# A graph-attention encoder: the one-hot of the ratings made by ScalarE, and VectorE inputs moved from SBUF to PSUM

**Profiler page.** How to read it: one execution, slowest core, us unless ns; L and a number is a source line. 1 busy time by engine, 2 the same in 40 slices (tenths; PEclk the granted TensorE clock), 3 DMA queues, 4 the chain that set the end, 5 groups by cost and what they waited for, 6 DMA issues and landing times. The chain is left out here.

```text
span 2576.1 us, 50705 instructions
## 1 busy us (share of the span) xinstructions
PE 2430.4 (94%) x9987; PEld 1503.4 (58%) x9987; DVE 2097.9 (81%) x3634; ACT 1437.8 (56%) x2402; POOL 1918.2 (74%) x2022
## 2 busy tenths in 40 slices
PE   5999999999999999999999999999999999999997
PEld 3656566565665555656566565656565665565664
DVE  4878788787888878878788787888887888787887
ACT  2655565555555555555565555655555555555554
POOL 7777777777777777777777777777777777777772
PEclk9999999999999999999999999999999999999998
DMA  3222222222222222222222222222222222222220
GB/s 97 61 61 62 61 56 61 61 61 60 56 61 61 60 60 62 56 60 61 60 61 58 59 61 60 60 62 56 60 62 59 61 57 61 61 61 60 61 57 24
DMA packets 116803, 154.48 MB, mean 60 GB/s; under 512 B 65831, under 2 KB 79086, under 8 KB 116494
## 3 DMA queue, kind: packets, MB, share of 16 engines
q0 software_dynamic: 64576, 132.38, 19.6%
q1 hardware_dynamic: 46094, 18.96, 4.1%
q10 hardware_dynamic: 5952, 1.54, 0.3%
HBM read 150.60 MB, written 2.10 MB: 59 GB/s over the span
## 5 line engine op out<-in xcount | busy, mean ns | idle before, releaser
L401 POOL DMA_INDIRECT gathered<-in_item_emb,idx x2017 | 1916.9, 950 | 615.6 <-issue 604.9
L637 DVE SCALAR_TENSOR_TENSOR a_lo<-ps_a,a_hi 128x512 fp32r<-128x512 f32 x512 | 351.4, 686 | 279.5 <-ACT a_hi L486 277.1
L474 ACT ACTIVATE x_hi<-ps_l 128x512 fp32r<-128x512 f32 x512 | 303.9, 594 | 489.1 <-PE ps_l L790 487.2
L788 PE MATMUL ps_l<-e,w_f 128*128 128x512 f32 x1024 | 543.9, 614 | 10.0 <-DVE x_lo L622 7.4
L820 PE MATMUL ps_a<-x,wa_f 128*128 128x512 f32 x1024 | 523.4, 592 | 2.1 <-DVE a_lo L637 2.1
L480 ACT ACTIVATE x<-ps_l,b_col 128x512 f32<-128x512 f32 x512 | 350.7, 685 | 235.4 <-PE ps_l L714 225.6
L606 DVE COPY e<-ps_t 128x512 f32<-128x512 f32 x512 | 349.5, 683 | 85.4 <-PE ps_t L771 83.3
L790 PE MATMUL ps_l<-onehot,rating_st 128*128 128x512 f32 x512 | 414.6, 810 | 0.0
L622 DVE SCALAR_TENSOR_TENSOR x_lo<-ps_l,x_hi 128x512 fp32r<-128x512 f32 x512 | 350.8, 685 | 76.6 <-ACT x_hi L474 75.3
L822 PE MATMUL ps_a<-ind,user_st 128*128 128x512 f32 x512 | 408.2, 797 | 0.0
L771 PE MATMUL ps_t<-cst,gathered 128*128 128x128 f32 x2017 | 314.5, 278 | 95.8 <-DMA gathered<-in_item_emb,idx 92.4
(11 more groups left out here) (66 smaller groups left out, 2565.3 us busy)
## 6 DMA issues: line engine op xcount, KB each, us to landing
user_rows<-in_user_emb SPq DMA_DIRECT2D x3968, 0.5 KB
gathered_x<-in_item_emb ACTq DMA_DIRECT2D x2976, 0.5 KB
gathered<-in_item_emb,idx POOLq DMA_INDIRECT x2017
gathered_x<-in_item_emb SPq DMA_DIRECT2D x992, 0.5 KB
rate_raw<-in_ratings SPq DMA_DIRECT2D x128, 80.0 KB
idx<-in_edge_idx SPq DMA_DIRECT2D x128, 8.0 KB
x<-in_node_of_edge SPq DMA_DIRECT2D x1, 2048.0 KB, 13.6
out_rows_dram<-out_rows SPq DMA_DIRECT2D x32, 64.0 KB
```

Of the source, the lines that this page charges most:

```text
L401: return nc.gpsimd.indirect_dma_start(out=dst, out_offset=None, in_=table, in_offset=bass.IndirectOffsetOnAxis(ap=index, axis=0))
L637: nc.vector.scalar_tensor_tensor(a1_lo[:, k, :], ps_a1[:], 0.0, a1_hi[:, k, :], ALU.max, ALU.subtract).then_inc(s_a1_lo, 1)
L788: nc.tensor.matmul(ps_l1[:], w1_f[:, 0, :], e[:, t % 2, :], start=True, stop=False)
```

**Old kernel.**

- time, median of 3 runs: 2575.14 us (2574.53 to 2577.07)
- profiled execution, its own time: 2577.94 us
- its span in the trace: 2576.1 us
- PE (TensorE matmul) busy: 2430.4 us, 94%
- DVE (VectorE) busy: 2097.9 us, 81%
- ACT (ScalarE) busy: 1437.8 us, 56%
- POOL (GpSimd) busy: 1918.2 us, 74%
- one-hot, L570 on DVE: x128, median 682 ns
- granted TensorE clock: 0.986

**Task.**

```python
e = item_emb[uv_adjacency]            # 4096 x 64 rows of 128
r = rating_emb[ratings]               # 5 rows of 128
p = user_emb[nodes]
x = relu(concatenate([e, r], axis=-1) @ w1 + b1)
x = relu(x @ w2 + b2)
pb = broadcast_to(p[:, None, :], x.shape)
a = relu(concatenate([x, pb], axis=-1) @ wa1 + ba1)
a = relu(a @ wa2 + ba2)
logits = (a @ wa3 + ba3)[..., 0]
attn = softmax(logits, axis=-1)
return einsum('nk,nkd->nd', attn, x)
```

**Modification.** The one-hot is no longer one VectorE comparison of the ratings with the row's number k, but two ACTIVATEs on ScalarE, |k - r| and then relu(1 - that). VectorE's user instructions keep the sum with the bias in PSUM, where its input was, and read it from there; `den_w` reads its mask from a copy in PSUM; and `den_w`, `rden` and `user_split` stand at other places in VectorE's program.

```diff
--- before.py
+++ after.py
@@ -58,7 +58,7 @@
 
 R_PT, R_PCOPY, R_PW, R_PX = 12, 12, 13, 14
 R_USER0, R_USER1 = 15, 4
-R_ONEHOT = 2
+R_ONEHOTS = (2, 6, 10, 14)
 R_DEN_W, R_DEN_T, R_RDEN, R_OUT = 6, 7, 8, 11
 
 H_MAX, H_EXP = 0, 1
@@ -156,6 +156,7 @@
         ind_f = x2[:, 0:HT, :]
         a2 = sb("a2", [P, A2_SLOTS, TILE])
         rate_raw = sb("rate_raw", [P, GQ, TILE], I32)
+        apart = sb("apart", [P, TILE])
         onehot = sb("onehot", [P, 2, TILE], F32R)
         idx = sb("idx", [P, GQ, QT * CPT], I32)
         nidx = sb("nidx", [P, 1], I32)
@@ -167,7 +168,6 @@
 
         user_rows0, user_rows = sb("user_rows0", [P, D]), sb("user_rows", [P, D])
         user_T = sb("user_T", [P, GT, 2, NPT])
-        user_x = sb("user_x", [P, 2, D])
         user_s = sb("user_s", [P, 2, D], F32R)
         user_st = sb("user_st", [P, 2, D], F32R)
 
@@ -186,6 +186,7 @@
         ps_a2, ps_bc, ps_lg, ps_m = ps("ps_a2"), ps("ps_bc"), ps("ps_lg"), ps("ps_m")
         ps_out = ps_ut = ps_m[:, 0:P]
         ps_den = ps_m[:, P:P + 1]
+        ps_row = ps_m[:, P + 2:P + 2 + QT]
         ps_uw = ps_m[:, 2 * P:4 * P]
 
 
@@ -208,7 +209,7 @@
         s_a1_hi, s_a2f = sem("s_a1_hi"), sem("s_a2f")
         s_x1_lo = sem("s_x1_lo")
         s_a1_lo, s_mul, s_sum = sem("s_a1_lo"), sem("s_mul"), sem("s_sum")
-        s_onehot = sem("s_onehot")
+        s_apart, s_onehot = sem("s_apart"), sem("s_onehot")
         s_ut, s_utc, s_uw = sem("s_ut"), sem("s_utc"), sem("s_uw")
         s_ux, s_us, s_ust = sem("s_ux"), sem("s_us"), sem("s_ust")
         s_max, s_maxb, s_sub, s_exp = sem("s_max"), sem("s_maxb"), sem("s_sub"), sem("s_exp")
@@ -446,6 +447,17 @@
             nc.scalar.copy(rating_T[:], ps_m[:, 0:P]).then_inc(s_rtc, 1)
             act.wait_ge(s_ut, 1)
             copy_user()
+
+            def make_onehot(g, q):
+
+                act.wait_ge(s_rate, (g + 1) * 16 * QT)
+                nc.scalar.activation(apart[:], rate_raw[:, q, :], ACT.Abs, scale=-1.0,
+                                     bias=cst[:, C_RATING:C_RATING + 1]).then_inc(s_apart, 1)
+                act.wait_ge(s_apart, g * GQ + q + 1)
+                nc.scalar.activation(onehot[:, q % 2, :], apart[:], ACT.Relu, scale=-1.0,
+                                     bias=cst[:, C_ONE:C_ONE + 1]).then_inc(s_onehot, 1)
+
+            make_onehot(0, 0)
 
             def load_item_offsets(r):
                 at = X_SP + X_ROUND * (r - X_FIRST)
@@ -495,6 +507,12 @@
                                              bias=ba2_col[:, 0:1]).then_inc(s_a2f, 1)
                     if items:
                         load_items(part, r, 3)
+                    if r in R_ONEHOTS:
+                        q = (R_ONEHOTS.index(r) + 1) % GQ
+                        if q and group_live(g, 0):
+                            make_onehot(g, q)
+                        if not q and group_live(g, 0) and group_live(g, -1):
+                            make_onehot(g + 1, q)
                     if r == R_PCOPY and group_live(g, 0) and group_live(g, -1):
                         act.wait_ge(s_ut, g + 2)
                         copy_user()
@@ -553,6 +571,7 @@
                                          ALU.mult))
             step(nc.vector.scalar_tensor_tensor(rating_w[:], rating_x[:], cst[:, C_LO:C_LO + 1],
                                                 rating_s[:], ALU.mult, ALU.add))
+            step(nc.vector.tensor_copy(ps_row, cst[:, C_ROW:C_ROW + QT]))
             for q in range(QT):
                 last = nc.vector.tensor_scalar(rating_st[:, q, :], rating_w[:],
                                                cst[:, C_QUAD + q:C_QUAD + q + 1], None, ALU.mult)
@@ -564,39 +583,30 @@
                 nc.vector.tensor_scalar(x_off[:], xidx_row[:], ROW_BYTES, None, ALU.mult
                                         ).then_inc(s_x_off, 1)
 
-            def make_onehot(g, q, more):
-
-                dve.wait_ge(s_rate, (g + 1) * 16 * QT)
-                nc.vector.tensor_tensor(
-                    onehot[:, q % 2, :], rate_raw[:, q, :],
-                    cst[:, C_RATING:C_RATING + 1].broadcast_to([P, TILE]), ALU.is_equal
-                ).then_inc(s_onehot, 1)
-
             def user_split(g):
 
                 dve.wait_ge(s_uw, g + 1)
                 nc.vector.tensor_tensor(
-                    user_x[:], ps_uw.rearrange("p (h d) -> p h d", h=2),
+                    ps_uw.rearrange("p (h d) -> p h d", h=2),
+                    ps_uw.rearrange("p (h d) -> p h d", h=2),
                     ba1_all[:].rearrange("p (a d) -> p a d", a=1).broadcast_to([P, 2, D]), ALU.add
                 ).then_inc(s_ux, 1)
                 dve.wait_ge(s_ux, g + 1)
-                nc.vector.tensor_tensor(
-                    user_s[:].rearrange("p h d -> p (h d)"),
-                    user_x[:].rearrange("p h d -> p (h d)"),
-                    cst[:, C_SGN + 1:C_SGN + 2].broadcast_to([P, 2 * D]), ALU.mult
-                ).then_inc(s_us, 1)
+                nc.vector.tensor_scalar(user_s[:].rearrange("p h d -> p (h d)"), ps_uw,
+                                        cst[:, C_SGN + 1:C_SGN + 2], None, ALU.mult
+                                        ).then_inc(s_us, 1)
 
             def user_join(g, half):
 
                 dve.wait_ge(s_us, g + 1)
                 nc.vector.scalar_tensor_tensor(
-                    user_st[:, half, :], user_x[:, half, :], cst[:, C_LO + 1:C_LO + 2],
-                    user_s[:, half, :], ALU.mult, ALU.add).then_inc(s_ust, 1)
+                    user_st[:, half, :], ps_uw[:, D * half:D * half + D],
+                    cst[:, C_LO + 1:C_LO + 2], user_s[:, half, :], ALU.mult, ALU.add
+                ).then_inc(s_ust, 1)
 
             user_split(0)
             user_join(0, 0)
             user_join(0, 1)
-            make_onehot(0, 0, True)
 
             def group(g, rounds):
                 for r in range(rounds):
@@ -637,13 +647,22 @@
                         nc.vector.scalar_tensor_tensor(a1_lo[:, k, :], ps_a1[:], 0.0,
                                                        a1_hi[:, k, :], ALU.max, ALU.subtract
                                                        ).then_inc(s_a1_lo, 1)
-                    if r % QT == R_ONEHOT:
-                        q = (r // QT + 1) % GQ
-                        if q and group_live(g, 0):
-                            make_onehot(g, q, True)
-                        if not q and has_next:
-                            make_onehot(g + 1, q, True)
-
+                    if group_live(g, 1):
+                        if r == R_DEN_W:
+
+                            dve.wait_ge(s_den, g * GQ)
+                            shape = [P, GQ, QT, NPT]
+                            nc.vector.tensor_tensor(
+                                den_w[:], den[:].rearrange("p k (a n) -> p k a n", a=1).broadcast_to(shape),
+                                ps_row.rearrange("p (b q a) -> p b q a", a=1, b=1)
+                                .broadcast_to(shape), ALU.mult).then_inc(s_den_w, 1)
+                        if r == R_RDEN:
+                            dve.wait_ge(s_den_t, g)
+                            if group_live(g, 2):
+                                dve.wait_ge(s_out_c, g - 1)
+                            nc.vector.reciprocal(rden[:], ps_den).then_inc(s_rden, 1)
+                    if r == R_PX and has_next:
+                        user_split(g + 1)
                     if r == R_HALF0 and group_live(g, 0) and group_live(g, -2):
                         for part in range(2):
                             dve.wait_ge(s_user[part], (g + 1) * (16 * USER_ROWS))
@@ -653,8 +672,6 @@
                         user_offsets(g + 2, 1)
                     if r == R_XOFF and has_next:
                         item_offsets(g + 1)
-                    if r == R_PX and has_next:
-                        user_split(g + 1)
                     if r == R_USER0 and has_next:
                         dve.wait_ge(s_a1, done(g, HT - 1, 0))
                         user_join(g + 1, 0)
@@ -686,21 +703,6 @@
                         if r % QT == H_EXP:
                             k = (r - LOGIT_DELAY) % GT // QT
                             nc.vector.reduce_sum(den[:, k, :], logits, axis=AX.X).then_inc(s_den, 1)
-
-                    if group_live(g, 1):
-                        if r == R_DEN_W:
-
-                            dve.wait_ge(s_den, g * GQ)
-                            shape = [P, GQ, QT, NPT]
-                            nc.vector.tensor_tensor(
-                                den_w[:], den[:].rearrange("p k (a n) -> p k a n", a=1).broadcast_to(shape),
-                                cst[:, C_ROW:C_ROW + QT].rearrange("p (b q a) -> p b q a", a=1, b=1)
-                                .broadcast_to(shape), ALU.mult).then_inc(s_den_w, 1)
-                        if r == R_RDEN:
-                            dve.wait_ge(s_den_t, g)
-                            if group_live(g, 2):
-                                dve.wait_ge(s_out_c, g - 1)
```

(1 more changed line is left out.)

**Predicted.** The prediction took GpSimd's row gathers as the bound: 2575.1 us less 10 us of gather stretching, with nothing added on the path by ScalarE, gives 2565 us, range 2561 to 2571.

**Effect.** Run time stayed within half a per cent, down by 0.35%.

The changed kernel takes 2568.04 us (median of 7 runs, 2566.47 to 2568.38) against 2576.64 us for the kernel before (7 runs, 2574.53 to 2578.12): 8.6 us less, ratio 0.9965 with a 95% interval of 0.9954 to 0.9977. The profiled executions lie further apart: spans of 2564.6 and 2576.1 us, own times of 2566.47 and 2577.94 us.

A forecast was written before the change was run, and what follows sets the result against it.

The forecast's parts named there:

- What bounds the kernel: GpSimd's row gathers set the end: the pace of 2017 gathers, plus a start of some 4 us and a 39 us tail.
- Which instruction held them: Steady part: a 1.36 us gather ended just behind user_s, both inputs in SBUF; the one-hot covered its beginning.
- The size of the gain: Gathers in the steady part: 9 to 11 us of the 11.2 us of stretching go, all on the path.
- What ScalarE pays: ScalarE: 128 times two ACTIVATEs of about 0.65 us, some 165 us added, costing nothing on the path.
- The strongest way to the other side: Pairs before x_hi each delay TensorE over a microsecond, using up its 92.4 us; about 2600 us; slower given 0.04.
- VectorE's relief: VectorE: the 87 us of one-hots taken off it were never on the path.

**Why the prediction was right, and where a step of it missed.**

The prediction said 2565 us, by 9 to 11 us from gathers (the indirect DMAs that GpSimd issues for the item rows) that VectorE no longer holds up, with nothing on the path added by ScalarE. The kernel took 2568.04 us against 2576.64 us before, 8.6 us less. The main cause of the gain is that GpSimd's gathers, which set the end, are no longer held by VectorE instructions with both inputs in SBUF, the one-hot above all (SBUF and PSUM are the core's two on-chip memories): with the one-hot put back on VectorE, the rest of the change kept, the kernel took 2578.71 us if its second input was read from SBUF and 2571.49 us if the same column was read from PSUM (kernel before on that chip: 2579.29 us). Its gathers took 7.6 us less in the second case, and the median gather was 947 ns in both.

**What bounds the kernel: right.** The prediction took the end from the pace of 2017 gathers, because GpSimd's queue showed no wait over its issue gap of 0.3 us while TensorE waited 92.4 us for rows. Between the two traces the gathers' busy time fell by 11.3 us, the last gather began 11.4 us earlier, and the span fell by 11.5 us. With an extra VectorE instruction added in each round (one run each), the gathers took 16.3 us more if both its inputs were in SBUF than if one was in PSUM, and so did the kernel.

**Which instruction held them: the step that missed.** The prediction put the held gather of 1.36 us down to `user_s`, since the gather ended 0.03 us behind it, and only said of the one-hot that it covered the gather's beginning. It was the one-hot. A held gather, one that takes 0.97 us or more where 0.94 is usual, ends 0.82 us after the end of the two-SBUF-input instruction that was running when it began (43 of the 46 in the trace before; `user_s` is that instruction for two of them, with 0.4 us, the one-hot for 26, with 8.8 us), and `user_x` and `user_s` behind a one-hot happen to end 0.80 us after it. With only the one-hot moved, and `user_s`, `user_st` and `den_w` left with two SBUF inputs, the kernel took 2572.97 us against 2579.29, 6.3 us of the gain, and the time that gathers were held fell to 1.0 us, from 10.9 us in the trace before. The total was not harmed, because the prediction counted all the held time and the change takes every one of these instructions away from two SBUF inputs. That it came out is luck for this step: had the diff changed `user_s` alone, such a forecast would have been wrong.

**The size of the gain: near, somewhat too large.** The prediction took 11.2 us of held time in the steady part from one traced execution and expected 9 to 11 us, 10 in its sum; that execution's trace lost 11.5 us, but the medians moved by 8.6. The traced execution of before had taken 2577.94 us, 1.3 us above the median of 2576.64, and the changed kernel's traced one 2566.47 us, 1.6 us below its median. How much is held depends on where in the gather's period of 1.25 us the one-hots fall. That this differs from execution to execution is not shown, as each kernel has one trace, but the spreads fit it: on one chip the kernel before spread over 7.4 us (2574.45 to 2581.90, 20 runs) and the kernel with the one-hot back on VectorE and read from SBUF over 4.5 us (11 runs), while with its column in PSUM it spread over 1.8 us (6 runs). Of the 3.0 us between 2565 and 2568.04, this is 1.4; most of the rest, 1.5 us, is the base: the first three runs of the kernel before had a median of 2575.14 us, all seven 2576.64.

**What ScalarE pays: right that it costs nothing, its length put too small.** The prediction gave the two ACTIVATEs 0.65 us each, 165 us in all; they took 0.722 and 0.724 us, 185 us, and ScalarE's busy time rose by 169 us. None of it showed in the time: ScalarE's wait for TensorE ahead of `x_hi` fell from 487.2 to 318.0 us. With the pair run twice per one-hot the kernel took 2565.38 us, 9.9 us below the kernel before on its chip.

**The strongest way to the other side**, that each pair of ACTIVATEs in front of `x_hi` holds up TensorE by over a microsecond and the kernel takes 2600 us, did not come. TensorE's waits for gathered rows were 83.7 us after the change and 86.0 us with the pair run twice, so it had them to give away in both.

**VectorE's relief: right that it was worth nothing.** With the one-hots on VectorE and read from PSUM, the kernel gained 7.8 us of its 2579.29 all the same.

The Trainium skill's rule in "SBUF — State Buffer", section "SBUF: two separate sides", is that a VectorE instruction with two SBUF inputs and a GpSimd instruction that reads SBUF lock each other out, whichever starts first, for the whole instruction. The runs agree for the one direction: gathers wait for VectorE's end, and one that begins up to 0.12 us before the VectorE instruction does not (none of 37). They don't show the other: the extra instruction took 419 ns in the median from SBUF and 418 ns from PSUM, though 366 of 507 began inside a gather; only where both began within about 0.04 us of each other was it longer, by up to 0.07 us.

**What to carry to other kernels.**

When gathers issued by GpSimd set the pace, look in its timeline for instructions above their usual length, and put each one down to what VectorE was running when it began, not to what ended beside it. Moving one input of such a VectorE instruction to PSUM, even a 128 x 1 column that is broadcast, frees the gathers as well as moving the work to another engine. Judge the worth by held time summed over the trace, and take one traced execution as a sample of a number that varies.

**What the runs showed of the hardware that I had not expected.**

- The order of the starts decides to about 0.02 us: a gather that began 0.01 us before a two-SBUF-input instruction took 0.94 us, one that began 0.02 us after it 1.21 us. A held gather ends 0.82 us after the holder's end.
- Two SBUF inputs are not needed: `x_off`, a TENSOR_SCALAR of 1 x 128 int32 that reads one tile in SBUF and writes one there, held three gathers by 0.02 to 0.03 us in the two kernels with the one-hot put back, and they too end 0.82 us after it. In the trace before, three gathers that began inside `x_off` went on being held by the `user_st` that started 0.03 to 0.07 us after them.
- A second input of one column, broadcast over 512 from SBUF, counts as an SBUF input like a full tile: the one-hot with it held 22 of the 29 gathers that began inside one, and with the column in PSUM none of 69.
- VectorE instructions that read one input from SBUF and one from PSUM (`weighted`, `a_lo`, `x_lo`), or one from SBUF alone (the sum over `weighted`), held nothing that shows: gathers that began while one of them ran alone took 0.94 us on average, and at most 0.96, in 133, 250, 194 and 236 cases of the trace before, behind 60 us.
- An undisturbed gather took 944 ns in the median of five of the traces (943.8 on average) and 947 ns in the three of one chip (946.1 on average); over 2017 gathers the averages make 4.6 us, over half of the kernel's change, so times of different chips can't be set against each other here.
